# Six transformer layers in tiles of 128 tokens: attention heads handled in two halves of eight, the FFN in three chunks, and new orders on all five engines

**Trace summary.** The page is one execution under the profiler, slowest core; times in us unless marked ns, Lnnn a source line. Parts: engine busy times, 40 slices in busy tenths (PEclk is TensorE's granted clock), DMA queues, the critical chain, the costliest instruction groups (busy, mean ns, idle before and its releaser), DMA issues. The chain is left out here.

```text
span 449.2 us, 10776 instructions; the slowest of 8 cores (446.4 to 449.2 us)
## 1 busy us (share of the span) xinstructions
PE 385.8 (86%) x3846; PEld 263.8 (59%) x3846; DVE 310.2 (69%) x693; ACT 306.0 (68%) x574; POOL 236.6 (53%) x187
## 2 busy tenths in 40 slices
PE   0794856879999999999999999999999999997764
PEld 0342432447676675767657676666767657575653
DVE  3388567487777777877777787777777777783422
ACT  1355213467978788796887979788797877876532
POOL 6103312585764659556584664856457665754010
PEclk9997867699999999999999999999999999998967
DMA  8930000275262082620724317444157111222000
GB/s 192 263 144 2 0 0 0 68 141 111 57 189 60 11 193 57 194 65 13 181 69 139 110 33 144 107 105 127 48 108 142 43 49 48 56 66 50 18 7 6
DMA packets 18053, 38.37 MB, mean 85 GB/s; under 512 B 4944, under 2 KB 6352, under 8 KB 17232
## 3 DMA queue, kind: packets, MB, share of 16 engines
q1 hardware_dynamic: 18000, 37.67, 33.8%
HBM read 19.37 MB, written 0.20 MB: 44 GB/s over the span
## 5 line engine op out<-in xcount | busy, mean ns | idle before, releaser
L769 POOL TENSOR_TENSOR ts<-u 128x1024 f32<-128x1024 f32 x36 | 85.4, 2372 | 71.7 <-PE pT L1047 64.5
L774 POOL TENSOR_TENSOR ts<-ts,rs 128x1024 f32<-128x1024 f32 x36 | 68.5, 1902 | 23.7 <-DVE rs L929 23.5
L936 DVE TENSOR_TENSOR u<-pH,tab 128x512 f32<-128x512 f32 x72 | 49.6, 688 | 38.5 <-ACT sq L827 38.2
L1038 PE MATMUL pH<-w,xT 128*128 128x512 f32 x144 | 73.8, 620 | 0.6 <-ACT xT L820 0.6
L780 POOL TENSOR_TENSOR pr<-pr,den 128x512 f32<-128x512 f32 x36 | 37.4, 1043 | 34.6 <-DVE den L964 32.8
L1047 PE MATMUL pT<-consts,ts 128*128 128x128 f32 x288 | 44.0, 280 | 7.1 <-POOL ts L774 7.1
L939 DVE TENSOR_TENSOR u<-pH,tab 128x512 f32<-128x512 f32 x72 | 48.9, 680 | 0.0
L1084 PEld LDWEIGHTS pT<-pBD,vp 128*64 128x64 f32 x1152 | 38.4, 144 | 14.2 <-ACT pBD L876 13.1
L827 ACT ACTIVATE sq<-pH 128x512 f32<-128x512 f32 x72 | 41.3, 596 | 7.1 <-PE pH L1038 5.9
L1059 PEld LDWEIGHTS pH<-kT,qBD 128*64 128x64 f32 x1152 | 36.5, 138 | 15.4 <-issue 15.4
L810 ACT ACT_TABLE_LOAD x35 | 44.9, 1283 | 0.6
(11 more groups left out here) (162 smaller groups left out, 638.7 us busy)
## 6 DMA issues: line engine op xcount, KB each, us to landing
vp<-vb SPq DMA_DIRECT2D x276, 64.0 KB, 2.4
w<-in_Wqkv SPq DMA_DIRECT2D x6, 1536.0 KB, 9.8
ffn<-in_ffn SPq DMA_DIRECT2D x6, 537.0 KB, 10.7
wo<-in_Wo SPq DMA_DIRECT2D x6, 512.0 KB, 8.1
rows<-in_rows SPq DMA_DIRECT2D x6, 192.0 KB, 6.3
consts<-in_consts SPq DMA_DIRECT2D x1, 648.0 KB, 10.7
att<-in_att SPq DMA_DIRECT2D x1, 577.5 KB, 6.5
att<-in_att SPq DMA_DIRECT2D x1, 576.0 KB, 7.8
```

Of the source, the lines that this page charges most:

```text
L769: nc.gpsimd.tensor_tensor(ts[:, i], u1[:, i], u2[:, i], ALU.add).then_inc(added[i], 1)
L774: nc.gpsimd.tensor_tensor(part, part, bcast(rs[:, i * H:(i + 1) * H], DH), ALU.mult)\
L936: nc.vector.tensor_tensor(u1[:, j, cols].rearrange("p (h d) -> p h d", d=DH), bank[:].rearrange("p (h d) -> p h d", d=DH), over_heads(tab[ ...
L1038: nc.tensor.matmul(ring.bank(kind, m, i)[:], xT[:, l % 2, t * P:(t + 1) * P], w[:, l % 2, c * HALF:(c + 1) * HALF], start=True, stop=True) ...
```

**Old kernel.**

| what | value |
|---|---|
| time, median of 3 runs | 465.1 us (451.18 to 467.99) |
| span of the profiled execution | 449.2 us on core 5 (446.4 to 449.2 over the cores) |
| the profiled execution's mean granted TensorE clock, core 5 | 0.949 of full speed |
| TensorE matmuls (PE) | 385.8 us busy, 86% of the span |
| VectorE (DVE) | 310.2 us, 69% |
| ScalarE (ACT) | 306.0 us, 68% |
| GpSimd (POOL) | 236.6 us, 53% |

**Computes.**

```
x = attn_layer(shift_tokens(x), Wqkv, qs, ksc, Wo) + x        # six times
x = ffn_layer(shift_tokens(x), g, bln, W1, b1, W2, b2) + x
attn_layer: q, k, v = split(x @ Wqkv)                         # D=128 -> 3 x (16 heads x 64), f32
            q, k = l2norm(q) * qs, l2norm(k) * ksc; rotary embedding with scale
            each window of 32 queries looks at its own and the previous window (64 keys)
            softmax(q k' * 8, masked) @ v, then @ Wo          # 1024 -> 128
ffn_layer:  layernorm, @ W1 (128 -> 2 x 341), a * gelu(gate), @ W2 (341 -> 128)
```

**Modification.**

- Parts are regrouped by heads. Half h (0 or 1) holds eight heads of q (`2h`) and of k (`2h+1`). Norm, floor, root, Newton step, rotation sum, scaling, scores, softmax and values each work on one half; the scores of a half cover all four windows.
- GpSimd's sum and scaling go from two instructions of 128x1024 to four of 128x512 per unit. The small norm-root steps on ScalarE and VectorE run twice per unit, on half the columns each.
- Wo's accumulation is split in two steps of four matmuls (`out_w`, `out_w2`), each waiting for its own half of the values. The bank is announced as full when the second closes it, for which the ring keeps a separate list of fills.
- The FFN hands over its three chunks one by one from gelu to product to W2, through new semaphores.
- The mask matmul of the scores, and the carry matmul of the FFN's shift, stand ahead of the waits for their later operands.
- All five engines get new orders. TensorE's turn now holds the first head half's transposes of q and k, and its scores, at lag 0 and the probabilities' transpose of that half at lag 1; the largest lag is 2 everywhere.
- The banks stay five and three; the matmul shapes, their number and the DMA transfers' sizes are the same.

The diff, cut to its core (left out: the reshaped buffers and semaphores, and index changes of the same kind):

```diff
@@ -621,29 +627,30 @@
 
 TURN = {
     "tensor": [
-        ("rope", 1, 1), ("x_turn", 0, 0), ("v", 1, 1), ("qk", 0, 1), ("qk", 0, 0), ("probs", 2, 0),
-        ("qk", 0, 2), ("probs", 2, 1), ("qk", 0, 3), ("values", 2, 0), ("values", 2, 1), ("rope", 1, 2),
-        ("rope", 1, 0), ("out_w", 2, 0), ("rope", 1, 3), ("f_shift", 2, 0), ("v", 0, 0), ("scores", 1, 0),
-        ("f_turn", 2, 0), ("gate", 2, 0), ("value", 2, 0), ("scores", 1, 1), ("down", 2, 0),
+        ("x_turn", 0, 0), ("v", 1, 0), ("qk", 0, 1), ("qk", 0, 0), ("probs", 2, 1), ("qk", 0, 2), ("values", 2, 0),
+        ("rope", 1, 2), ("values", 2, 1), ("out_w", 2, 0), ("rope", 1, 3), ("out_w2", 2, 0), ("qk", 0, 3),
+        ("f_shift", 2, 0), ("v", 0, 1), ("scores", 1, 1), ("f_turn", 2, 0), ("rope", 0, 1), ("rope", 0, 0),
+        ("gate", 2, 0), ("value", 2, 0), ("scores", 0, 0), ("down", 2, 0), ("probs", 1, 0),
     ],
     "scalar": [
-        ("v", 1, 0), ("f_turn", 3, 0), ("gate", 3, 0), ("exp", 2, 0), ("x_turn", 0, 0), ("exp", 2, 1),
-        ("rope", 1, 1), ("qk", 0, 1), ("v", 1, 1), ("probs", 2, 0), ("qk", 0, 0), ("probs", 2, 1),
-        ("qk", 0, 2), ("qk", 0, 3), ("values", 2, 0), ("values", 2, 1), ("rope", 1, 2), ("rope", 1, 0),
-        ("rope", 1, 3), ("root", 0, 0),
+        ("x_turn", 0, 0), ("probs", 2, 0), ("root", 1, 1), ("qk", 0, 1), ("qk", 0, 0), ("v", 1, 0), ("probs", 2, 1),
+        ("values", 2, 0), ("rope", 1, 2), ("values", 2, 1), ("root", 0, 0), ("rope", 1, 3), ("exp", 1, 0),
+        ("qk", 0, 3), ("qk", 0, 2), ("v", 0, 1), ("f_turn", 2, 0), ("rope", 0, 1), ("rope", 0, 0), ("gate", 2, 0),
+        ("exp", 1, 1),
     ],
     "vector": [
-        ("rotate", 1, 3), ("out_w", 3, 0), ("f_stats", 3, 0), ("f_apply", 3, 0), ("newton", 1, 0),
-        ("max", 2, 0), ("rotate", 1, 2), ("shift", 2, 0), ("value", 3, 0), ("max", 2, 1), ("down", 3, 0),
-        ("shift", 2, 1), ("sum", 2, 0), ("sum", 2, 1), ("rotate", 0, 1), ("rotate", 0, 0), ("norm", 0, 0),
-        ("norm", 0, 1), ("floor", 0, 0),
+        ("sum", 2, 1), ("rotate", 1, 3), ("newton", 1, 1), ("max", 1, 0), ("rotate", 0, 1), ("norm", 0, 0),
+        ("rotate", 0, 0), ("floor", 0, 0), ("shift", 1, 0), ("out_w", 2, 0), ("newton", 0, 0), ("f_stats", 2, 0),
+        ("sum", 1, 0), ("f_apply", 2, 0), ("norm", 0, 1), ("max", 1, 1), ("rotate", 0, 2), ("value", 2, 0),
+        ("shift", 1, 1), ("down", 2, 0), ("floor", 0, 1),
     ],
     "gpsimd": [
-        ("over", 2, 1), ("scale", 1, 1), ("rope_add", 0, 0), ("x1b", 2, 0), ("f_root", 2, 0), ("scale", 0, 0),
-        ("tables", 0, 0), ("rope_add", 0, 1), ("over", 1, 0),
+        ("over", 2, 1), ("scale", 1, 2), ("rope_add", 1, 3), ("scale", 1, 3), ("rope_add", 0, 1), ("rope_add", 0, 0),
+        ("scale", 0, 1), ("f_root", 2, 0), ("scale", 0, 0), ("x1b", 2, 0), ("over", 1, 0), ("rope_add", 0, 2),
+        ("tables", 0, 0),
     ],
     "sync": [
-        ("load_w", 1, 0), ("load_small", -1, 0), ("move_v", 0, 0),
+        ("move_v", 1, 0), ("load_w", 1, 0), ("load_small", -1, 0),
     ],
 }
 
...
                 if kind == "rope_add":
 
-                    hold.emptied(pool, "qk", m, 2 * i)
-                    hold.emptied(pool, "qk", m, 2 * i + 1)
+                    h, j = divmod(i, 2)
+                    hold.emptied(pool, "qk", m, i)
                     if m >= 1:
-                        tr.filled(pool, "rope", m - 1, 2 * i)
-                        tr.filled(pool, "rope", m - 1, 2 * i + 1)
-                    nc.gpsimd.tensor_tensor(ts[:, i], u1[:, i], u2[:, i], ALU.add).then_inc(added[i], 1)
+                        tr.filled(pool, "rope", m - 1, i)
+                    nc.gpsimd.tensor_tensor(ts[:, h, j], u1[:, h, j], u2[:, h, j], ALU.add).then_inc(added[i], 1)
                 elif kind == "scale":
-                    rs_ready.wait(pool, m)
+                    h, j = divmod(i, 2)
+                    rs_ready.wait(pool, m, h)
                     added.wait(pool, m, i)
-                    part = ts[:, i].rearrange("p (h d) -> p h d", d=DH)
-                    nc.gpsimd.tensor_tensor(part, part, bcast(rs[:, i * H:(i + 1) * H], DH), ALU.mult)\
+                    part = ts[:, h, j].rearrange("p (h d) -> p h d", d=DH)
+                    nc.gpsimd.tensor_tensor(part, part, bcast(rs[:, h, 8 * j:8 * j + 8], DH), ALU.mult)\
                         .then_inc(scaled[i], 1)
...
@@ -892,12 +898,14 @@
 
                     use(GELU_SET)
                     tr.filled(act, kind, m, i)
-                    if m >= 1:
-                        tr.emptied(act, "value", m - 1, 0)
                     for k, (f0, fn) in enumerate(FT):
+                        if k < len(FT) - 1:
+                            u_ready.wait(act, m - 1, k)
+                        elif m >= 1:
+                            tr.emptied(act, "value", m - 1, 0)
                         ins = nc.scalar.activation(gl[0:fn, k], tr.bank(kind, m, i)[0:fn, k * P:(k + 1) * P], ACT.Gelu,
                                                    bias=ffn[0:fn, l % 2, F_COL + 3 + k:F_COL + 4 + k])
-                    ins.then_inc(tr.read(kind, m, i), 1)
+                        ins.then_inc(tr.read(kind, m, i) if k == len(FT) - 1 else gelu_done[k], 1)
 
             for kind, m, i in order_of("scalar"):
                 step(kind, m, i)
...
                 elif kind == "value":
                     tr.filled(dve, kind, m, i)
-                    tr.emptied(dve, "gate", m, 0)
                     if m >= 1:
                         tr.filled(dve, "down", m - 1, 0)
                     for k, (f0, fn) in enumerate(FT):
+                        if k == len(FT) - 1:
+                            tr.emptied(dve, "gate", m, 0)
+                        else:
+                            gelu_done.wait(dve, m, k)
                         ins = nc.vector.scalar_tensor_tensor(uT[0:fn, k], tr.bank(kind, m, i)[0:fn, k * P:(k + 1) * P],
                                                              ffn[0:fn, l % 2, F_COL + k:F_COL + k + 1], gl[0:fn, k],
                                                              ALU.add, ALU.mult)
-                    ins.then_inc(tr.read(kind, m, i), 1)
+                        ins.then_inc(tr.read(kind, m, i) if k == len(FT) - 1 else u_ready[k], 1)
...
                 elif kind == "scores":
 
-                    for j in range(4):
-                        tr.emptied(pe, "rope", m, j)
                     hold.free(pe, kind, m, i)
-                    nc.tensor.matmul(hold.bank(kind, m, i)[:].rearrange("p (h c) -> p h c", c=2 * WIN), identb[:],
-                                     over_heads(mask[:, int(t > 0 or i > 0)], HP), start=True, stop=True)
-                    for g in range(HP):
-                        for w2 in (2 * i, 2 * i + 1):
-                            k0 = t * P + w2 * WIN
-                            last = nc.tensor.matmul(hold.bank(kind, m, i)[64 * (w2 % 2):64 * (w2 % 2) + 64,
-                                                                          64 * g:64 * (g + 1)],
-                                                    qBD[:, m % 2, g, w2].rearrange("p c q -> p (c q)"),
-                                                    kT[:, g, k0:k0 + 2 * WIN], start=False, stop=True,
-                                                    skip_group_check=True)
+                    shown = mask[:] if t == 0 else mask[:, 1:2].broadcast_to([P, 2, 2 * WIN])
+                    nc.tensor.matmul(hold.bank(kind, m, i)[:].rearrange("p (u g c) -> p u g c", u=2, c=2 * WIN), identb[:],
+                                     shown.unsqueeze(2).broadcast_to([P, 2, 4, 2 * WIN]), start=True, stop=True)
+                    for j in range(2):
+                        tr.emptied(pe, "rope", m, 2 * i + j)
+                    for u in range(2):
+                        for g in range(4):
+                            for w2 in range(2):
+                                k0 = t * P + (2 * u + w2) * WIN
+                                last = nc.tensor.matmul(hold.bank(kind, m, i)[64 * w2:64 * w2 + 64,
+                                                                              64 * (4 * u + g):64 * (4 * u + g + 1)],
+                                                        qBD[:, m % 2, 4 * i + g, 2 * u + w2].rearrange("p c q -> p (c q)"),
+                                                        kT[:, 4 * i + g, k0:k0 + 2 * WIN], start=False, stop=True,
+                                                        skip_group_check=True)
                     last.then_inc(hold.full, 1)
...
-                elif kind == "out_w":
-                    tr.emptied(pe, "values", m, 0)
-                    tr.emptied(pe, "values", m, 1)
-                    pe.wait_ge(sems["ld_wo"], 16 * (l + 1))
-                    tr.free(pe, kind, m, i)
-                    for k in range(HP):
-                        last = nc.tensor.matmul(tr.bank(kind, m, i)[:, 0:D], oT[:, m % 2, k], wo[:, l % 2, k],
+                elif kind in ("out_w", "out_w2"):
+
```

(102 more changed lines are left out.)

39 lines of the change are left out of this document (18 added, 21 removed).

**Outcome.** The kernel now needs 4.6% less time.

| | before | after |
|---|---|---|
| time, median of 5 runs | 465.1 us (451.18 to 467.99) | 431.5 us (430.16 to 447.98) |
| ratio of undisturbed runs | 1 | 0.954, 95% interval 0.950 to 0.958 |
| span of the profiled execution | 449.2 us | 428.2 us |
| VectorE / ScalarE / GpSimd busy | 310.2 / 306.0 / 236.6 us | 333.3 / 317.6 / 247.7 us |

In some executions, of either kernel, the cores of one die run at a lower granted clock and the time is 3 to 4% longer; three of the five runs of before are such, so its median can't be set against that of after, and the ratios leave these runs out.

The account below looks back on a forecast made before the run. TensorE was taken to bound the steady part; 8.5 us from holes plus 4 at the end minus 4 for the fill gave 8.5 us saved: 443 from the lowest time before, 457 from the median. Predicted 449 us, range 437 to 463.

Parts of the forecast that it names:

- TensorE bounds the steady part: Steady turns: TensorE sets the 19.24 us turn, idling only twice, 0.55 and 0.26 us, 0.81 us in all.
- 18.4 us of each turn stay: Steady turns: matmuls are neither removed nor added, so 18.4 us of each 19.24 us turn stay.
- 0.5 of the 0.81 us of holes is filled: TensorE's two idle waits per turn: 0.5 of 0.81 us saved, times 17 turns, 8.5 us.
- Rope transposes between the FFN's transpose and the gate matmuls fill the first hole: TensorE's 0.55 us wait before the FFN's gate matmuls: rope transposes placed there should help fill most of it.
- scores and chunks fill the second: TensorE's 0.26 us wait before W2: scores between value and W2, and shorter chunk hand-overs, should fill most of it.
- Half a microsecond more on VectorE and ScalarE stays hidden: Steady turns: VectorE works 15.6, ScalarE 16.6 of 20 us, so some half a microsecond more on each stays hidden.
- The end saves 4 us: Last 17.9 us, nothing overlapping: one half's probabilities, values and Wo leave the chain, 4 us saved.
- the fill pays 4: Kernel start: turn 0 waits for a whole chain of norm, root, scaling and scores, about 4 us lost.
- The other side: First half's projection-to-scores chain misses its turn: 1 us per turn, about 13 us slower; slower by over 2%: 0.16.
- a gain of over 2%: Whole kernel: faster by over 2%, given a chance of 0.42.

**Why the prediction was right in direction and too small.**

**What the time came from.** The main cause is a shorter turn of TensorE, from one transpose of x to the next: 19.41 to 18.41 us, 15.0 of the 21.0 us that the profiled spans differ by. It takes two parts of the change together, the handing over of the FFN's three chunks one by one ("chunks") and the halves with their new orders. The table sets the kernels with neither, one or both of them side by side. It gives the interval from the start of a group of matmuls to the start of the next, summed per turn and averaged over the 8 or 9 whole turns between 200 and 380 us. It counts waits that the idle column doesn't show.

| us per turn | before | chunks alone | after without chunks | after |
|---|---|---|---|---|
| FFN transpose | 0.88 | 0.88 | 0.16 | 0.16 |
| gate and value | 1.43 | 1.43 | 1.34 | 1.34 |
| rope transposes | 2.20 | 2.19 | 1.89 | 1.89 |
| q/k projections | 3.72 | 3.72 | 3.58 | 3.58 |
| FFN shift | 0.41 | 0.41 | 0.31 | 0.31 |
| scores, with the waits that follow them | 2.49 | 2.16 | 3.52 | 2.75 |
| all others, the mask matmuls too | 8.25 | 8.27 | 8.35 | 8.38 |
| turn | 19.38 | 19.06 | 19.15 | 18.41 |

The halves and the new orders free 1.35 us in the first five rows. (With them go the early mask and carry matmuls and the earlier load of the gelu table, which were not taken out of the changed kernel.) Without the chunks 1.03 us of it come back behind the scores, as waits in front of the FFN's transpose and of W2. The chunks shorten the path from the transpose to W2 and take 0.77 us of that away; in the old order they took only 0.33 us. In ratios: chunks alone 0.989, the rest alone 0.985, together 0.954, where the product would be 0.974. Neither part explains the gain by itself. How much of the second part is the halves and how much the orders stays open: the changed code in the orders of the kernel before took 467.5 us, 3.2% more than before, and the new orders, which place steps of single halves, can't be had without them.

**TensorE bounds the steady part.** Right for both kernels of the change: the matmuls are the same 3846, and TensorE sat visibly idle for 0.80 us of a turn before and 0.52 us after. In the changed code with the old orders it was 2.1 us, a tenth of the turn. In the chain of work that ended last, of the changed kernel, TensorE has 61% of the span:

```profile
PE 61%; DVE 8%; issue 8%; POOL 5%; ACT 1%; DVEq 0%; POOLq 0%
```

**18.4 us of each turn stay, and 0.5 of the 0.81 us of holes is filled.** This step failed. The visible holes fell only from 0.81 to 0.52 us, 0.3 us and not 0.5; but the rest of the turn, taken as fixed, fell by 0.7 us, from 18.6 to 17.9. Some of it was waiting inside rows that the profile calls busy. In the kernel before four rope transposes (L1047) took 0.55 us, from 223.57 us to the start of the FFN's shift at 224.12, since the shift's weight load waited for VectorE:

```profile
224.12 0.30 PEld L1103 LDWEIGHTS pT<-x1w,consts 128*128 128x128 f32 x2 [0.18 <-DVE x1w L968]
```

In the changed kernel, with a part of Wo behind them, four take 0.43 us (from 235.20 to 235.63). How much of the 0.7 us is such waiting, and how much a change from one kind of matmul to another, was not parted. The saving was 1.00 us a turn, not 0.5, and 15.0 us, not 8.5. That the turn fell by more than all the holes it was read to have, 0.81 us, shows that idle time was the wrong measure.

**Rope transposes between the FFN's transpose and the gate matmuls fill the first hole; scores and chunks fill the second.** Right in kind: both are gone, and one of 0.52 us stands in front of the FFN's transpose. But the chunks were counted as a minor term, at most the 0.26 us before W2; the changed kernel without them took 445.5 us, 3.1% more than with them.

**Half a microsecond more on VectorE and ScalarE stays hidden.** Half wrong. VectorE worked 23.1 us more in the whole kernel, 1.3 us for each of the 18 units, and ScalarE 11.6 us, 0.6 us for each. VectorE's first instruction that writes xn, the FFN's normed input, took 0.31 us before and takes 0.92 us now, and TensorE waits 0.52 us a turn behind xn. What was added is hidden only in part.

**The end saves 4 us, as the probabilities, values and Wo of one half leave its last chain; the fill pays 4.** The signs held, the working did not. The end, from the last transpose of x on, saved 8.4 us, and the fill, the first two turns, paid 2.4. Of the first half only the transposes of the probabilities left the chain behind them (x8 before, x4 after); all 64 matmuls of the values and all 16 of Wo still follow, and this chain fell by 3.3 us. A part of that is the granted clock: the FFN's last gate and value matmuls took 2.93 us at 0.50 before and 1.59 us at 1.00 after, while the values and Wo, at 0.78 before and 0.68 after, took 0.8 us more. The estimate looked only at these last 18 us; the other 44 us from the last x transpose on, one more full turn and a half-filled one, gave 5.1 us. What the clock gave of the 8.4 us in all can only be estimated: among the cores of the kernel before, a clock of 0.90 instead of 0.88 in the end goes with an end shorter by 0.7 us, and among those of the changed kernel 0.96 instead of 0.93 does, so the step from 0.88 to 0.93 is worth one to two microseconds. Without the chunks the end is 56.3 us at nearly the same clock (0.92), so 2.8 us need them; with the orders of before it is 61.7 us, at 0.86.

**The other side: a late link in the first half's chain leaves a new hole in each turn.** A new hole of 0.52 us did come in each turn, but in front of the FFN's transpose and not from that chain, and it cost less than the others gave. A slower outcome is near, though: with the two rope transposes of the first half moved ahead of the FFN's transpose the kernel took 454.2 us, and in the orders of before the changed code took 467.5 us.

**The number.** 449 us and a range of 437 to 463 leaned on both the lowest and the median time of before. The same sum taken from the lowest alone gave 443; measured were 431.5 us, below the range, as the saving was more than twice the 8.5 us forecast. The turn of 19.24 us that it read is also one of the shorter ones, 19.41 being the mean. And it gave a gain of over 2% no greater chance than one within 2%, 0.42 each, so that the direction came out right says little.

**What to carry to other kernels.**

When several in-order engines take turns on one tile, measure a stage by the intervals between starts of its groups, not by idle time: small waits hide in rows called busy. Two changes on the same dependency path (more independent work, a shorter hand-over) can be worth more together than the sum: here 1.1% and 1.5% alone, 4.6% together. Before one is dropped for its small gain alone, try it beside the other. When an order is moved by one place, look also at which bank of the ring each step inherits. Check the granted clock at both ends of a kernel before a gain there is put down to the change.

**What the runs showed of the hardware.**

In this kernel small VectorE instructions that read SBUF took longer beside a GpSimd instruction. In the changed kernel, timeline of all engines:

```profile
239.24 1.04 POOL L782 TENSOR_TENSOR ts<-ts,rs 128x512 f32<-128x512 f32 x1
...
239.41 0.92 DVE L992 TENSOR_SCALAR xn<-x1w,mv,frs 128x64 f32<-128x64 f32 x1
```

And the instructions that write xn there, durations in ns as least, median and greatest:

```profile
L992 DVE TENSOR_SCALAR xn<-x1w,mv,frs x18: 333/921/1026, 110.4 to 420.6; 128x64 f32<-128x64 f32 x18
L993 DVE TENSOR_SCALAR xn<-pT,mv,frs x18: 330/332/334, 111.3 to 421.0; 128x64 f32<-128x64 f32 x18
```

L992 reads its input from SBUF and ends at 240.33 us, with GpSimd's instruction (240.28); L993 does the same work from PSUM and took 0.33 us each time. In all 18 turns L992 starts behind a GpSimd instruction and ends 0.04 to 0.05 us after it: in 16 turns a scaling of 1.04 us, and in the last two the writing of x1b (0.45 us), beside which it took only 0.33 and 0.43 us. In the kernel before GpSimd stood idle at that moment and the same instruction took 0.31 us in all 18 turns.

The Trainium skill, "SBUF — State Buffer", Who interferes with whom, says that VectorE in a two-port mode, which a `tensor_scalar` can enter, contends with GpSimd for a shared port pair, and that whoever issues first has it for the whole instruction while the other is fully blocked. The trace agrees in that L992, issued second, ends just behind GpSimd's instruction; in which mode it ran no run here shows. The same section says that a VectorE instruction with two SBUF inputs contends with a GpSimd instruction that reads SBUF. The Newton steps agree: with the changed code in the orders of before they took 0.17 us alone and up to 1.04 us beside GpSimd.

What is left of TensorE's holes in the steady part goes with this stretch. In those 16 turns, where L992 took 1.02 us the hole in front of the FFN's transpose was 0.59 us, and where it took 0.92 us the hole was 0.48 us. That the hole would go without it is not shown; a kernel without it wasn't run.
